# A selective-scan and router kernel on eight cores: PSUM copies of later tiles one slot later, router weights scaled on ScalarE

## The chip, the cores and the metric

The kernel runs on all eight cores of one Trainium2 chip (two dies of four cores). The metric is the device time of the slowest core, in microseconds. The program is the same on every core; only the data differ. Three runs of the kernel before gave 1629.6, 1629.99 and 1631.57 us; the median is 1629.99 us.

## The reference

The layer computes, for `x` of shape (4, 2048, 4096), with `xn = layernorm(x)`:

```python
xp = xn @ x_proj_w.T                       # 128 dt inputs, 16 B, 16 C
dt = softplus(xp[:, :128] @ dt_proj_w.T + dt_proj_b)
dA = exp(dt[..., None] * -exp(A_log));  dBx = dt[..., None] * B * xn[..., None]
h  = dA_t * h + dBx_t;  y_t = sum_n h * C_t        # scan over 2048 steps, 16 states
attn = y + D * xn
scores = softmax(xn @ router_weight.T + router_bias)      # 64 experts
w = the 8 largest scores of a token, zero elsewhere
ffn = xn * w.sum() + w @ expert_bias
out = x + attn + ffn
```

Each core takes one of the four batch entries and one half (2048) of the 4096 channels.

## The kernel before, in words

**Chunks, groups and slots.** The 2048 steps are cut into NK = 4 chunks of 512. Within a chunk the 2048 channels are NDC = 16 groups of 128. For a group the 16 states are taken in 8 pairs, so a chunk is 128 slots and the whole is NQ = 512 slots. `q` counts the slots from 0 to 511, and `j = q % 8` is the place in the group. In slot q:

- TensorE spreads dt*x times B into the PSUM tile `be` (pe_b, line 460, 16 matmuls; one slot ahead) and adds the products with C of slot q - 2 into `acc` (pe_s, line 489, 16 matmuls);
- ScalarE makes two tiles exp(dt*A) (act_exp, line 676). It may run up to three slots ahead of VectorE, since `ring` holds three such pairs;
- VectorE scans both states (dve_scan, line 799); it needs the two exps and `be`;
- GpSimd multiplies the pair by C (pool_c, line 881), and once in each group forms dt*x (pool_u, line 868, behind j = 2) and the first part of the output (pool_f, line 892, behind j = 6).

Once in each group come a matmul for dt (j = 1, drained by act_dt, lines 646 and 649, at j = 3), four transposes of dt*x (j = 4, drained by act_ut, line 655, at j = 6) and the add of `acc` on VectorE (dve_fin, line 806, inside slot j = 2).

**The next chunk's tokens, prepared meanwhile.** The 512 tokens of a chunk are four tiles r of 128 tokens. The tiles of the first chunk are prepared ahead of slot 0 (the prelude). Those of the other chunks are prepared during the chunk before: tile c of four starts 27 slots after tile c - 1 (FS = 27), and `ph` counts the slots since its start. By hand, each engine's program says what it does behind its slot's main work at which `ph`:

- 0 to 7: layer norm statistics on VectorE (line 742, 0.67 us each); 9 to 19: the rest of the norm on ScalarE (act_chain, act_norm, line 555);
- 12 to 26, even: TensorE transposes 512 channels into the PSUM tile `scr` (pe_tr, line 390); 14 to 28, even: ScalarE copies them out (act_ev, lines 568 and 573); 15 to 30: TensorE projects them (pe_pj, line 410);
- 32 to 38: router and transposes. ScalarE copies the projection out at 32 (act_xp). VectorE takes the 8 largest logits at 33 (dve_mx), ScalarE the exponentials and their sums at 35 (act_sm), then the token's mean, split into three parts, into columns 64 to 66 of `wdt` (act_mean). VectorE masks the exponentials and scales them into `wdt` at 35 (dve_w, lines 762 to 767). TensorE transposes `wdt` at 36 (pe_wt, line 428), ScalarE copies it out at 38 (act_wt, lines 626 and 628), and SyncE sends one row of it on at 40.

So tile c has its ph 35 in slot 35, 62, 89 and 116 of the chunk. The last chunk (k = 3) prepares nothing. In the last eight slots of each other chunk ScalarE also builds the next chunk's diagonal matrices (act_diag, line 637, eight instructions in each slot).

**Order.** Every engine runs its instructions in the order written. `scr` is one PSUM bank which all of dt, ut, tr, xt2 and wt share. scratch_order() lists their uses in TensorE's order; before each use TensorE waits until ScalarE has drained all uses ahead of it (pe_scr). In one slot TensorE does pe_b(q + 1), pe_s(q - 2), dt or ut, and then the tiles' work in the order of c. ScalarE does act_exp(q), act_dt, act_ut, act_diag, and then the tiles' work in that order. Where two tiles are under way, both have work in one slot: tile c at ph and tile c + 1 at ph - 27.

## Time and profile before

| what | value |
|---|---|
| median of three runs | 1629.99 us |
| the profiled execution's own time | 1632.59 us |
| its span, slowest core (core 4) | 1630.9 us |
| spans of the eight cores | 1624.4 to 1630.9 us |
| mean granted TensorE clock, core 4 | 0.968 |
| four transposes of a tile (L390) / one transpose of `wdt` (L428), on TensorE | 0.66 / 0.32 us |
| busy: VectorE / TensorE / GpSimd / ScalarE | 1420.1 / 1374.3 / 1366.7 / 1071.4 us |

Busy time is the time in which an engine has an instruction at work. The granted clock is a share of TensorE's full speed of 2.4 GHz: 1.00 is the upper of its two levels, 0.50 the lower, 1.2 GHz. The profile's times count from the first instruction of the slowest core. Instructions of one engine overlap at their ends by some 0.1 us, so a chain of them is read from start to start.

### The profile page before, as it was taken

Reading aid. Unit: us, or ns where it says so; the run is one execution under the profiler, and the core shown is the slowest. Engines: PE = TensorE matmul, PEld = TensorE weight load, DVE = VectorE, ACT = ScalarE, POOL = GpSimd, SP = SyncE. Lnnn points to the kernel's source line nnn. Section 1 sums busy time; section 2 is a strip of 40 time slices with the busy share of each in tenths; the row PEclk is TensorE's granted clock in tenths of the full one; section 3 lists DMA queues with packets and bytes.
Section 4 is the critical chain, followed back from the end, with each engine's and each line's share of the span. In section 5 each row is a group of like instructions: output and inputs, shape, how many; then the busy total and the mean of one; then the engine's idle time right before and its main releaser. Section 6 shows DMA issues by size and latency. Waiting matters only on the chain.

```text
span 1630.9 us, 50484 instructions; the slowest of 8 cores (1624.4 to 1630.9 us)
## 1 busy us (share of the span) xinstructions
PE 1374.3 (84%) x18512; PEld 959.6 (59%) x18576; DVE 1420.1 (87%) x1401; ACT 1071.4 (66%) x2330; POOL 1366.7 (84%) x651
## 2 busy tenths in 40 slices
PE   0557989898987899989897898989899788888887
PEld 0445656565665666656565565656566566666664
DVE  4558898989898999989888989898989899999997
ACT  2555767676777767676768676767676855555553
POOL 1017988797988988888898898979798899999998
PEclk9879999999999999999999999999999999999999
DMA  7665322222225322323234322222121411111110
GB/s 250 160 156 148 79 67 66 73 60 86 60 86 140 65 83 52 99 47 92 54 95 105 74 60 80 59 86 61 41 60 32 143 41 41 41 41 41 40 35 15
DMA packets 124036, 126.90 MB, mean 78 GB/s; under 512 B 75346, under 2 KB 108754, under 8 KB 121554
## 3 DMA queue, kind: packets, MB, share of 16 engines
q1 hardware_dynamic: 123794, 123.66, 29.3%
q8 instruction: 153, 2.51, 0.7%
q14 instruction: 89, 0.73, 0.2%
HBM read 89.80 MB, written 33.82 MB: 76 GB/s over the span
## 4 chain that ended last, share of the span: by engine, by line
PE 43%; issue 17%; ACT 14%; DVE 12%; POOL 7%; DMA 3%; another core or an unknown queue 1%; SPq 1%; ACTq 0%; POOLq 0%; DVEq 0%
PE be L460 17%; PE acc L489 15%; DVE ring L799 8%; ACT ring L676 6%; POOL ring L881 6%; PE scr L390 3%; PE fpj L410 3%; ACT bd L637 3%; DVE bns L742 2%; DMA xt_sb<-x 2%; PE acc L481 2%; PE scr L440 1%; POOL us L868 1%; PE acc L475 1%
## 5 line engine op out<-in xcount | busy, mean ns | idle before, releaser
L799 DVE TENSOR_TENSOR_SCAN ring<-ring,hst,be 128x512 f32<-128x512 f32 x1024 | 1241.7, 1263 | 136.3 <-PE be L460 64.8
L881 POOL TENSOR_TENSOR ring<-ring,crep 128x1024 f32<-128x1024 f32 x512 | 1203.3, 2373 | 154.3 <-DVE ring L799 151.0
L676 ACT ACTIVATE ring<-dts,a_neg 128x512 f32<-128x512 f32 x1024 | 674.3, 711 | 52.0 <-DVE ring L799 51.8
L460 PE MATMUL be<-bd,uts 64*128 64x128 f32 x8192 | 610.8, 290 | 73.5 <-DVE ring L799 65.7
L460 PEld LDWEIGHTS be<-bd,uts 64*128 64x128 f32 x8192 | 513.9, 192 | 205.5 <-issue 204.7
L489 PE MATMUL acc<-ring,idf 64*64 64x256 f32 x8192 | 566.5, 392 | 36.1 <-POOL ring L881 30.0
L489 PEld LDWEIGHTS acc<-ring,idf 64*64 64x64 f32 x8192 | 280.2, 134 | 166.6 <-issue 57.6
L410 PE MATMUL fpj<-wcat,xn 128*128 128x224 bf16 x512 | 90.6, 271 | 43.3 <-ACT stg L573 34.8
L568 ACT ACTIVATE xn<-scr 128x512 bf16<-128x512 f32 x96 | 57.1, 594 | 104.1 <-PE fpj L410 94.4
L868 POOL TENSOR_TENSOR us<-dts,xnt 128x512 f32<-128x512 f32 x64 | 82.5, 1288 | 38.0 <-ACT dts L649 30.4
L661 ACT ACTIVATE hst<-ring 128x2 f32<-128x2 f32 x384 | 75.7, 197 | 54.0 <-DVE ring L799 53.9
L646 ACT ACTIVATE dts<-scr,bvec_sb 128x512 f32<-128x512 f32 x64 | 43.9, 686 | 96.5 <-remote 95.8
L655 ACT ACTIVATE uts<-scr 128x512 f32<-128x512 f32 x64 | 38.1, 595 | 100.6 <-PE scr L440 100.6
L410 PEld LDWEIGHTS fpj<-wcat,xn 128*128 128x128 bf16 x512 | 43.5, 101 | 82.7 <-issue 78.5
L742 DVE BATCH_NORM_STATS2 bns<-xt_sb 128x6 f32<-128x512 f32 x112 | 73.9, 670 | 17.1 <-DMA xt_sb<-x 17.1
L390 PE MATMUL scr<-idf,xt_sb 128*128 128x128 f32 x384 | 62.4, 285 | 26.4 <-ACT dts L646 15.7
L892 POOL TENSOR_TENSOR f<-wsb,xnp 128x512 f32<-128x512 f32 x64 | 81.9, 1279 | 0.0
L390 PEld LDWEIGHTS scr<-idf,xt_sb 128*128 128x128 f32 x384 | 40.3, 141 | 56.0 <-issue 56.0
L555 ACT ACTIVATE xt_sb<-xt_sb,mom 128x1024 f32<-128x1024 f32 x56 | 68.6, 1230 | 0.1
L637 ACT ACTIVATE bd<-id,bnat 128x64 f32<-128x64 f32 x192 | 48.3, 342 | 6.5 <-PE be L460 6.5
L806 DVE TENSOR_TENSOR f<-acc,f 128x512 f32<-128x512 f32 x64 | 43.0, 672 | 7.0 <-PE acc L489 6.2
L440 PE MATMUL scr<-idf,us 128*128 128x128 f32 x256 | 42.8, 291 | 7.2 <-POOL us L868 6.3
(78 smaller groups left out, 480.3 us busy)
## 6 DMA issues: line engine op xcount, KB each, us to landing
xt_sb<-x SPq DMA_DIRECT2D x14, 2048.0 KB, 10.6
xns<-stg SPq DMA_DIRECT2D x128, 128.0 KB, 2.6
xnt<-xns SPq DMA_DIRECT2D x64, 256.0 KB, 3.6
crep<-bcs SPq DMA_DIRECT2D x32, 512.0 KB, 4.9
xnp<-xns SPq DMA_DIRECT2D x128, 128.0 KB, 3.1
out<-f SPq DMA_DIRECT2D x128, 128.0 KB, 2.6
ring<-wcat SPq DMA_DIRECT2D x4, 896.0 KB, 15.9
bd<-x SPq DMA_DIRECT2D x1, 2048.0 KB, 30.7
```

The lines of the kernel that those rows point to most:

```text
L390: ti = T.transpose(out[:, m * 128 : (m + 1) * 128], xt_of(r)[:, (4 * i + m) * 128 : (4 * i + m + 1) * 128], idf[:])
L410: mi = T.matmul(fpj[:, 0:224], half(xn16, i & 1)[:, m * 128 : (m + 1) * 128], wc3[:, dc, :], start=(dc == 0), stop=False, skip_group_check ...
L460: mi = T.matmul(be[q & 1][:, h * 512 + c * 128 : h * 512 + (c + 1) * 128], half(uts, g & 1)[h * 64 : h * 64 + 64, c * 128 : (c + 1) * 128] ...
L489: mi = T.matmul(acc[h * 64 : h * 64 + 64, ch * 512 : ch * 512 + HT], idf[ch * 64 : ch * 64 + 64, ch * 64 : ch * 64 + 64], half(hC[q % 5], ...
L637: ai = A.activation(diag_of(j, c).rearrange("p (t n) -> p n t", n=2)[:, i, :], id64[:], AF.Copy, bias=0.0, scale=bnat[:, col : col + 1])
L661: A.activation(hst[:, dc * N + 2 * j : dc * N + 2 * j + 2], pair(hE[q % 3])[:, :, TB - 1], AF.Copy, bias=0.0, scale=1.0).then_inc(a_he, 1)
L676: A.activation(half(aE[q % 3], i), half(dts, g & 1), AF.Exp, bias=0.0, scale=a_neg[:, n : n + 1]).then_inc(a_ex, 1)
L742: vi = V.bn_stats(bns[:, m * 6 : m * 6 + 6], xt_of(r)[:, m * 512 : (m + 1) * 512])
L799: V.tensor_tensor_scan(half(hE[q % 3], i), half(aE[q % 3], i), be[q & 1].rearrange("p (t n) -> p n t", n=2)[:, i, :], hst[:, n : n + 1], O ...
L868: G.tensor_tensor(half(us, g & 1).rearrange("p (c h t) -> p h c t", c=NTT, h=2), half(dts, g & 1).rearrange("p (h c t) -> p h c t", c=NTT, ...
L881: G.tensor_tensor(hC[q % 5], hE[q % 3], crep[:, j * 1024 : (j + 1) * 1024], Op.mult).then_inc(g_c, 1)
L892: G.tensor_tensor(pair(half(f1, g & 1)), wsb[:, (k & 1) * HT : (k & 1) * HT + HT].unsqueeze(1).to_broadcast([128, 2, HT]), pair(half(xnp, ...
```

## The change

Four things are changed.

- act_ev of a later tile moves from the even ph 14 to 28 to the odd ph 15 to 29, and inside its slot from behind act_dt, act_ut and act_diag to directly behind act_exp. The DMAs that send its copy on move from ph 16 to 22 to ph 17 to 23.
- dve_w keeps two reciprocals and the masking product; the weight sum (line 766) and the scaling (line 767) become two ScalarE instructions in a new act_w at ph 37. One wait of VectorE on itself goes. dve_w moves from ph 35 to 36.
- pe_wt moves from ph 36 to 39, act_wt from 38 to 41, and the two DMAs behind it from 40 and 41 to 43 and 44. pe_wt waits for act_w alone.
- act_mean moves from ph 35 to ph 24. In the prelude act_w stands before the last of the four act_ev of the next tile, and for the last tile between act_mean and act_wt.

```diff
--- before.py
+++ after.py
@@ -54,7 +54,7 @@
                     add(("tr", r, ph // 2 - 6))
                 if ph == 33:
                     add(("xt2", r))
-                if ph == 36:
+                if ph == 39:
                     add(("wt", r))
     return use
 
@@ -165,7 +165,7 @@
     a_ex, a_he, a_dt, a_scr = sem("a_ex"), sem("a_he"), sem("a_dt"), sem("a_scr")
     a_st, a_n, a_xp, a_sm, a_db = sem("a_st"), sem("a_n"), sem("a_xp"), sem("a_sm"), sem("a_db")
     a_ev0, a_set, a_e1 = sem("a_ev0"), sem("a_set"), sem("a_e1")
-    a_md, a_ml = sem("a_md"), sem("a_ml")
+    a_w, a_ml = sem("a_w"), sem("a_ml")
 
     v_sc, v_fin, v_mx, v_w = sem("v_sc"), sem("v_fin"), sem("v_mx"), sem("v_w")
     v_set, v_bn0, v_ev0, v_loc = sem("v_set"), sem("v_bn0"), sem("v_ev0"), sem("v_loc")
@@ -350,7 +350,7 @@
             if q >= 2 and (q - 2) // NJ % NDC == NDC - 1 and (q - 2) // NJ + 1 < NG:
                 sp_reload((q - 2) // NJ // NDC + 1, (q - 2) % NJ)
             for r, ph in slots(q):
-                if 16 <= ph < 24 and ph % 2 == 0:
+                if 17 <= ph < 25 and ph % 2 == 1:
                     sp_spill(r, ph // 2 - 8)
                 if r == NTT and ph == 9:
                     sp_x(r + 1)
@@ -358,9 +358,9 @@
                     sp_x(r + 2)
                 if ph == 37:
                     sp_bc(r)
-                if ph == 40:
+                if ph == 43:
                     sp_wr(r)
-                if ph == 41 and r % NTT == NTT - 1:
+                if ph == 44 and r % NTT == NTT - 1:
                     sp_ws(r // NTT)
         sp_out(NG - 1)
         SY.wait_ge(l_out[0], 32 * (NG // 2))
@@ -422,8 +422,7 @@
         T.transpose(scr[0:32, 128:256], xpn_of(r)[:, 128:160], idf[:]).then_inc(p_scr, 1)
 
     def pe_wt(r):
-        T.wait_ge(v_w, r + 1)
-        T.wait_ge(a_md, r + 1)
+        T.wait_ge(a_w, r + 1)
         pe_scr(("wt", r))
         T.transpose(scr[0:97, 0:128], wdt[:], idf[:]).then_inc(p_scr, 1)
 
@@ -532,7 +531,7 @@
                     pe_pj(r, (ph - 15) // 2, (ph - 15) % 2)
                 if ph == 33:
                     pe_xt2(r)
-                if ph == 36:
+                if ph == 39:
                     pe_wt(r)
         for q in range(NQ - LAG, NQ):
             pe_s(q)
@@ -616,7 +615,14 @@
         A.activation(mh16[:, 1:2], wdt[:, NE + 1 : NE + 2], AF.Copy, bias=0.0, scale=1.0).then_inc(a_ml, 1)
         A.wait_ge(a_ml, 4 * r + 4)
         A.activation(wdt[:, NE + 2 : NE + 3], mh16[:, 1:2], AF.Identity, bias=wdt[:, NE + 1 : NE + 2],
-                     scale=-1.0).then_inc(a_md, 1)
+                     scale=-1.0)
+
+    def act_w(r):
+
+        A.wait_ge(v_w, r + 1)
+        A.activation(wdt[:, 0:NE], e64[:], AF.Copy, bias=0.0, scale=smx[:, 11:12])
+        A.activation(wdt[:, 96:97], smx[:, 10:11], AF.Identity, bias=smx[:, 12:13],
+                     scale=smx[:, 11:12]).then_inc(a_w, 1)
 
     def act_wt(r):
         k, c = divmod(r, NTT)
@@ -689,6 +695,8 @@
             if r >= 1:
                 act_xp(r - 1)
             for p in range(4):
+                if r >= 1 and p == 3:
+                    act_w(r - 1)
                 act_ev(r, 2 * p)
                 if r + 1 < NTT:
                     act_norm(r + 1, p)
@@ -703,6 +711,7 @@
         act_sm(NTT - 1)
         act_dt(0)
         act_mean(NTT - 1)
+        act_w(NTT - 1)
         act_wt(NTT - 1)
         act_ut(0)
         A.wait_ge(v_set, 2)
@@ -710,6 +719,9 @@
         for q in range(NQ):
             g, j = divmod(q, NJ)
             act_exp(q)
+            for r, ph in slots(q):
+                if 15 <= ph < 31 and ph % 2 == 1:
+                    act_ev(r, ph // 2 - 7)
             if j == 3 and g + 1 < NG:
                 act_dt(g + 1)
             if j == 6 and g + 1 < NG:
@@ -721,15 +733,16 @@
                     act_chain(r)
                 if ph in (10, 13, 16, 19):
                     act_norm(r, (ph - 10) // 3)
-                if 14 <= ph < 30 and ph % 2 == 0:
-                    act_ev(r, ph // 2 - 7)
                 if ph == 32:
                     act_xp(r)
+                if ph == 24:
+                    act_mean(r)
                 if ph == 35:
                     act_xt2(r)
                     act_sm(r)
-                    act_mean(r)
-                if ph == 38:
+                if ph == 37:
+                    act_w(r)
+                if ph == 41:
                     act_wt(r)
 
 
@@ -751,20 +764,17 @@
         if r >= 1:
             V.wait_ge(v_w, r)
         V.max(smx[:, 0:8], lg).then_inc(v_loc, 1)
-        V.wait_ge(v_loc, 4 * r + 1)
+        V.wait_ge(v_loc, r + 1)
         V.tensor_scalar(smx[:, 8:9], smx[:, 0:1], -1.0, None, Op.mult).then_inc(v_mx, 1)
 
     def dve_w(r):
         lg = xpn_of(r)[:, 160:224]
         V.wait_ge(a_sm, r + 1)
         if r >= 1:
-            V.wait_ge(p_scr, filled(("wt", r - 1)))
-        V.reciprocal(smx[:, 11:12], smx[:, 9:10]).then_inc(v_loc, 1)
-        V.scalar_tensor_tensor(e64[:], lg, smx[:, 7:8], e64[:], Op.is_ge, Op.mult).then_inc(v_loc, 1)
-        V.reciprocal(smx[:, 12:13], mo(r, 5)).then_inc(v_loc, 1)
-        V.wait_ge(v_loc, 4 * r + 4)
-        V.scalar_tensor_tensor(wdt[:, 96:97], smx[:, 10:11], smx[:, 11:12], smx[:, 12:13], Op.mult, Op.add)
-        V.tensor_scalar(wdt[:, 0:NE], e64[:], smx[:, 11:12], None, Op.mult).then_inc(v_w, 1)
+            V.wait_ge(a_w, r)
+        V.reciprocal(smx[:, 11:12], smx[:, 9:10])
+        V.reciprocal(smx[:, 12:13], mo(r, 5))
+        V.scalar_tensor_tensor(e64[:], lg, smx[:, 7:8], e64[:], Op.is_ge, Op.mult).then_inc(v_w, 1)
 
     def dve_ev(r, i):
         n = 8 * r + i
@@ -854,7 +864,7 @@
                     dve_bn(r, ph)
                 if ph == 33:
                     dve_mx(r)
-                if ph == 35:
+                if ph == 36:
                     dve_w(r)
         dve_fin(NG - 1)
 

```

## Rows read from the trace of the kernel before

**Rows 1.** The page's part 4, the chain that ended last, by engine.
```profile
PE 43%; issue 17%; ACT 14%; DVE 12%; POOL 7%; DMA 3%; another core or an unknown queue 1%; SPq 1%; ACTq 0%; POOLq 0%; DVEq 0%
```

**Rows 2.** Windows: chunks 1 and 3. Columns: stretch, length, engines' busy time (count), clock, DMA.
```profile
508.60:897.80 389.20, 343.12 (x4632) 236.46 (x4647) 350.34 (x336) 276.30 (x637) 339.56 (x161) 0.97 0.31 77
...
1287.00:1623.20 336.20, 297.72 (x4337) 210.39 (x4349) 316.34 (x272) 191.42 (x302) 334.77 (x160) 1.00 0.16 39
```

**Rows 3.** Groups by line, VectorE, 200 to 1300 us: busy, mean ns, idle before.
```profile
L766 DVE SCALAR_TENSOR_TENSOR wdt<-smx 128x1 f32<-128x1 f32 x12 | 25.1, 2095 | 1.3
L767 DVE TENSOR_SCALAR wdt<-e,smx 128x64 f32<-128x64 f32 x12 | 6.2, 515 | 0.0
```

**Rows 4.** Timeline of chunk 1, tile 1, slots 62 to 68: start, duration, instruction [idle before].
```profile
695.99 0.14 DVE L762 RECIPROCAL smx<-smx 128x1 f32<-128x1 f32 x1
696.04 0.27 DVE L763 SCALAR_TENSOR_TENSOR e<-xpn,smx,e 128x64 f32<-128x64 f32 x1
696.22 2.37 POOL L881 TENSOR_TENSOR ring<-ring,crep 128x1024 f32<-128x1024 f32 x1 [1.09 <-DVE ring L799]
...
696.49 2.12 DVE L766 SCALAR_TENSOR_TENSOR wdt<-smx 128x1 f32<-128x1 f32 x1
...
698.53 1.33 DVE L767 TENSOR_SCALAR wdt<-e,smx 128x64 f32<-128x64 f32 x1
...
702.37 2.08 PE L460 MATMUL be<-bd,uts 64*128 64x128 f32 x16 [1.82 <-DVE ring L799]
...
714.55 1.28 DVE L799 TENSOR_TENSOR_SCAN ring<-ring,hst,be 128x512 f32<-128x512 f32 x1 [0.54 <-PE be L460]
```

**Rows 5.** Timeline, chunk 1, the same places of tiles 0, 2 and 3.
```profile
614.43 0.14 DVE L762 RECIPROCAL smx<-smx 128x1 f32<-128x1 f32 x1
...
628.39 2.56 DVE L799 TENSOR_TENSOR_SCAN ring<-ring,hst,be 128x512 f32<-128x512 f32 x2
...
780.07 0.14 DVE L762 RECIPROCAL smx<-smx 128x1 f32<-128x1 f32 x1
...
798.31 1.28 DVE L799 TENSOR_TENSOR_SCAN ring<-ring,hst,be 128x512 f32<-128x512 f32 x1 [0.25 <-POOL ring L881]
...
860.88 0.85 DVE L763 SCALAR_TENSOR_TENSOR e<-xpn,smx,e 128x64 f32<-128x64 f32 x1
...
870.25 2.03 ACT L637 ACTIVATE bd<-id,bnat 128x64 f32<-128x64 f32 x8 [2.17 <-PE be L460]
```

**Rows 6.** Windows, columns as in rows 2: stretches behind tiles 0 and 1.
```profile
619.70:623.10 3.40, 3.29 (x28) 2.61 (x32) 3.27 (x3) 2.37 (x6) 3.29 (x2) 0.51 0.00 0
701.60:708.40 6.80, 6.03 (x52) 4.50 (x56) 5.42 (x5) 2.86 (x6) 5.81 (x3) 0.50 0.14 35
```

**Rows 7.** Timeline: the pace of one slot on TensorE, ScalarE and VectorE.
```profile
858.82 1.16 PE L460 MATMUL be<-bd,uts 64*128 64x128 f32 x16
...
859.13 0.19 ACT L661 ACTIVATE hst<-ring 128x2 f32<-128x2 f32 x1
...
859.91 1.09 PE L489 MATMUL acc<-ring,idf 64*64 64x256 f32 x16
860.46 0.19 ACT L661 ACTIVATE hst<-ring 128x2 f32<-128x2 f32 x1
...
1299.06 11.80 DVE L799 TENSOR_TENSOR_SCAN ring<-ring,hst,be 128x512 f32<-128x512 f32 x10
```

**Rows 8.** Groups by line, ScalarE, whole span, columns as in rows 3.
```profile
L555 ACT ACTIVATE xt_sb<-xt_sb,mom 128x1024 f32<-128x1024 f32 x56 | 68.6, 1230 | 0.1
...
L646 ACT ACTIVATE dts<-scr,bvec_sb 128x512 f32<-128x512 f32 x64 | 43.9, 686 | 96.5 <-remote 95.8
...
L637 ACT ACTIVATE bd<-id,bnat 128x64 f32<-128x64 f32 x192 | 48.3, 342 | 6.5 <-PE be L460 6.5
...
L626 ACT ACTIVATE wd<-scr 67x128 bf16<-67x128 f32 x16 | 4.3, 271 | 27.2 <-PE scr L428 27.1
```

**Rows 9.** Waits, whole span: who waited for whom, us in total, times, longest.
```profile
ACT xn L568 <- PE fpj L410: 94.4, 66, 2.9
```

## The prediction

> **What bounds the kernel now.** I read the chain by engine first. It is spread: PE 43%, issue 17%, ACT 14%, DVE 12% [rows 1]. No engine alone is the bound, so I went to windows by chunk, and there the reader is to see that chunk 1, which prepares the next chunk's tiles, takes 389.2 us and the last, which prepares none, 336.2 us [rows 2]. In the last chunk POOL is busy 334.8 of 336.2 us: that is the floor. In chunk 1 POOL is busy 339.6, DVE 350.3 and PE 343.1 of 389.2 us: about 39 us of it belong to places where engines wait for each other in turn. The groups by line name one such place: L766, a single column per partition, takes 2095 ns on average, and L767 515 ns [rows 3]. The timeline shows why. L763 started at 696.04 and took 0.27; POOL's product started at 696.22 for 2.37 us; L766 started at 696.49 and ended at 698.61, with POOL's product (698.59); L767 then took 1.33 [rows 4]. So VectorE's weight code stands behind a GpSimd instruction, and the next scan begins 3.7 us behind the last one.
>
> The Trainium skill's page "SBUF — State Buffer", section "Who interferes with whom", says that a VectorE instruction with two inputs in SBUF shares a port pair with GpSimd, and that whoever starts first holds it to the end of its instruction. The durations above agree.
>
> Behind these stalls TensorE runs at half clock: granted 0.50 for 3.4 us behind tile 0 and for 6.8 us behind tile 1 [rows 6], and in the same way behind tile 2, after it had idled in the stall (its be matmuls then took 2.08 us against 1.16 [rows 4, 7]). That makes nine such stretches in three chunks.
>
> **The change, part by part.** Pace of one slot: scans 2.36 us (11.80 for ten, five slots), be to acc 1.09 and acc as much, ScalarE's hst and two exps 1.33 (859.13 to 860.46) [rows 7]. Norm piece 1.15, dt drain 1.3, wt drain 0.55 (twice 271 ns), the new act_w 0.45 (its first instruction is like L637, 342 ns unpipelined, some 0.25 in a row) [rows 8].
>
> *VectorE, what is left.* Two reciprocals and L763: I take 0.35 us, plus its wait for POOL. Bounds: 0.27 with POOL free [rows 4], 0.85 where it started against a running product and came in at its end [rows 5], and 2.4 if it starts just behind a product, as L766 does. Now L762 starts at the scans' end, less the 0.08 by which instructions overlap, L763 0.05 later and POOL's product 0.18 behind L763 [rows 4]; one more reciprocal ahead moves L763 by 0.05 to 0.08, still before POOL by about 0.1. Where POOL is at work already (slot 35's scans were not lengthened), its product ends about 0.14 after the scans do, and L763 comes in there. I take 0.40 for tiles 0 to 2 and 0.93 for tile 3.
>
> *A new wait.* act_w at a tile's slot 37 waits for VectorE's slot 36. ScalarE may be three slots ahead, so it stands there some 3 us and loses its lead. Queued behind act_w: the next tile's norm piece, the exps of slot 38 on, and the wt drain at 41. Count from the end of slot 36's scans, t = 0, tile 0: act_w ends 0.9, norm 2.05, exps of slot 38 3.4 (first at 2.7), ut drain 3.9, slot 39 5.2, slot 40 6.5, norm 7.65, slot 41 9.0, wt drained 9.55. The scans of slot 37 end at 2.75, so VectorE loses at most 0.1 to ScalarE.
>
> *A new place where TensorE waits.* In slot 39 TensorE now does wt and right behind it the next tile's first transposes, and these need `scr` drained by act_wt, which ScalarE reaches in its slot 41. TensorE: the scans of slot 38 end at 5.1, then be and acc to 7.4, wt with its gap to 8.2; it waits to 9.65: 1.4 us for tile 0, 0.9 to 1.0 for tiles 1 and 2 (tile 3 has no successor). Four transposes (0.66 us in the table) and be make slot 41's be ready at 11.5; its scan starts at 11.6.
>
> *Sum by tile,* from the end of the slot-35 scans (L762's start plus 0.08, L763's plus 0.03) to the first scan of slot 41:
> - Tile 0: before 614.5 to 629.65 (the second scan of the pair that starts at 628.39), 15.1 us [rows 5]; after 2.36 + 11.6 = 14.0. Gain 1.1.
> - Tile 1: before 696.07 to 714.55, 18.5 us [rows 4]; after, with the dt drain before slot 41, 2.36 + 12.4 = 14.8. Gain 3.7.
> - Tile 2: before 780.15 to 798.31, 18.15 us [rows 5]; after 2.97 (slot 36 holds the fin add) + 11.5 = 14.5. Gain 3.7.
> - Tile 3: before, from slot 35's end at 860.9 to the first diagonal at 870.25, 9.35 us [rows 5]; after 2.36 + 0.93 + 2.36 (slot 118) + 1.1 (be) + 0.15 = 6.9. Gain 2.4. But act_wt now falls in slot 122 of the chunk, among the diagonals, where ScalarE paces the slots (2.03 us of L637 beside 1.33): minus 0.55. Net 1.9.
>
> Together 10.4 us in a chunk, 31.2 in three. TensorE's position counts since from there (ph 14 on) it paces the slots: be ends just ahead of the scan.
>
> *act_ev one slot later.* It ends ScalarE's waits for TensorE, 94.4 us in 66 [rows 9], but these hid behind ScalarE's lead: no time. It can cost: at four places in a chunk the transposes stand one slot before dt or ut, and `scr` is drained up to 0.3 us late: 0 to 3.6 us, I take 1.2. If the freed lead did matter, it would gain (rival C). *act_mean at 24*: about 1 us of small instructions in a slot where the lead covers them; without that cover 9 x 1 us. The DMAs moved (spills, two sends) go by SyncE, whose queue runs ahead of VectorE by two slots; their data are wanted 8 slots and more later: 0; if a send held up the C reloads at the chunk's end, 1 to 2 us a chunk.
>
> *Prelude.* Its four dve_w meet no product of POOL's by the order of the program, so the gain is small, and act_w stands ahead of an act_ev for which TensorE soon asks, and ahead of the last wt, on which the first sends hang. 4 x 0.45 = 1.8 at most, 0 at least; I take 1.2. Clock: the new 1.4 us idle of TensorE at tile 0 may bring a half-speed stretch of 3.4 us, a loss of 1.7 in each chunk; I take 1.5 in all.
>
> 31.2 - 1.2 - 1.2 - 1.5 = 27.3 us off. The profiled execution took 1632.59 us (span 1630.9), 2.6 over the median of the runs, 1629.99. Off the median: 1602.7, rounded to 1603.
>
> **Rivals.**
> - *A. TensorE stays cold.* At the three new waits it idles in every chunk, and windows at 0.50 follow as now. A window of 3.4 to 6.8 us at half speed in a stretch that TensorE paces costs 1.7 to 3.4. Nine of them: 15 to 30 us back, 1618 to 1633, middle 1622. For it: the idles are 0.9 to 1.4 us long in a region already loosely filled. Against: what brought the fall before was a stall of 3.7 us on VectorE, with 1.82 us of it seen as one wait of TensorE's [rows 4].
> - *B. The masking product takes L766's place.* L763 too has two SBUF inputs. If one more reciprocal makes it start behind POOL's product, it takes 2.4 us, act_w, in order behind it, holds ScalarE 2 us longer, and the wt drain and the transposes come 2 us later. Per chunk 0.9 - 1.7 - 1.7 + 0.1 = 2.4 gained; but the cold stretches stay (1.7 + 3.4 + 3.4), which makes 6.1 lost: 18 us slower with the prelude's 1.2, about 1648. It decides from a start of L763 over 0.15 us behind the scans' end, with POOL idle before. Against: the order of starts now leaves 0.1 us.
>  By the skill's rule (same page and section) L763 contends as L766 did, and the start alone decides; the trace agrees at 860.88 (0.85 us).
> - *C. ScalarE's freed waits count.* With 94.4 us of waits gone, dt and ut are drained sooner where TensorE stands for them, and act_w's loss of lead heals at once. If TensorE's waits at the three new places vanish (1.4 + 0.9 + 0.9) a chunk, and as much elsewhere: 10 to 15 us more, 1590.
> - *D. It does nothing:* the stall only passes to POOL's queue. POOL is 50 us from full in chunk 1 [rows 2], so hardly.
>
> **How the numbers follow.** Forecast 0.62, A 0.18, B 0.07, C 0.11, D 0.02. The forecast's own range is 1596 to 1612. From 1591 to 1624 all but about 0.17 is held. A difference under 0.2% (3.3 us) is about what a measurement of this kernel can't tell from no change. Faster: forecast, C and most of A, 0.89. Same: 0.04 (A's end and D). Slower: 0.07 (B).
>
> **What would show it.** L763 near 0.3 to 0.5 us at tiles 0 to 2 and under 1 at tile 3, L766's form gone from VectorE, chunks 0 to 2 near 379 us each and chunk 3 unchanged at 336. act_w with an idle of some 3 us before it, released by VectorE. TensorE's transposes at ph 12 waiting for act_wt about 1 to 1.5 us, nine times. Windows of half clock only at the chunks' starts. It would be wrong if L763 took 2 us (B), if half-clock stretches stand behind tiles 0 to 2 (A), or if the exps of slot 38 released scans by over 0.5 us (the lost lead costs more than I took).

## The result and the profile after

Four runs of the changed kernel gave 1613.55 to 1617.22 us, median 1616.41; four of the kernel before gave a median of 1630.78. The ratio is 0.9901, with a 95% interval of 0.9873 to 0.9929: 16 us faster by the ratio, 14.4 by the medians. The forecast was 27.3 off. The sign was right. 1616.41 us lies above the forecast's own range, 1596 to 1612, and inside the 1591 to 1624 that held all but 0.17 of the chances; a little under half of the gain is missing. Runs in which the cores of one die had a lower clock are left out everywhere; experiment 2 keeps two of its five runs for that reason.

The profiled execution took 1613.55 us (span 1612.0, core 6), 19.0 less than that of before. Its chain by engine, the page's part 4, answers [rows 1]; it is as spread as before, with GpSimd up from 7% to 10%:

```profile
PE 39%; issue 19%; ACT 13%; DVE 13%; POOL 10%; DMA 3%; SPq 1%; POOLq 0%; DVEq 0%; ACTq 0%
```

The windows of chunks 1, 2 and 3 (columns as in [rows 2]):

```profile
499.72:884.52 384.80, 343.78 (x4649) 233.88 (x4648) 339.61 (x329) 279.49 (x645) 339.65 (x161) 0.99 0.31 78
884.50:1266.90 382.40, 342.08 (x4648) 232.93 (x4647) 339.83 (x328) 279.51 (x645) 339.61 (x161) 0.99 0.27 68
1266.90:1600.86 333.96, 300.49 (x4341) 210.01 (x4338) 316.86 (x272) 191.81 (x302) 332.53 (x158) 1.00 0.17 41
```

Chunk 1 is at 384.8 us, from 389.2; the forecast was near 379. The last chunk is unchanged but for the window's edges. The difference lies in the chunks that prepare tiles, so these were read slot by slot.

What was to go is gone. The groups by line, VectorE and ScalarE, 200 to 1300 us (busy, mean ns, idle before), answer [rows 3]:

```profile
L777 DVE SCALAR_TENSOR_TENSOR e<-xpn,smx,e 128x64 f32<-128x64 f32 x12 | 4.8, 403 | 0.0
...
L623 ACT ACTIVATE wdt<-e,smx 128x64 f32<-128x64 f32 x12 | 4.2, 348 | 28.4 <-DVE e L777 28.4
```

The masking product, now line 777, is, with two reciprocals, what is left on VectorE: 403 ns on average, 264 at the least, 773 at the most. Tile 1 of chunk 1, the place of [rows 4], in the timeline:

```profile
690.97 0.27 DVE L777 SCALAR_TENSOR_TENSOR e<-xpn,smx,e 128x64 f32<-128x64 f32 x1
691.05 1.31 POOL L902 TENSOR_TENSOR f<-wsb,xnp 128x512 f32<-128x512 f32 x1
...
691.15 2.45 DVE L809 TENSOR_TENSOR_SCAN ring<-ring,hst,be 128x512 f32<-128x512 f32 x2
```

L777 starts 0.08 us before GpSimd's instruction, and the next scan starts 0.18 us behind L777. The stall of 3.7 us is gone.

### Where the difference lies

I laid the starts of the scans of both kernels beside each other, core 4 before and core 6 after, and grouped the change of each slot's length by place. All is worked out from the two traces, in us:

```
                                  chunk 0  chunk 1  chunk 2    sum   forecast
four tiles (slots 20-72, 76-120)    -10.6     -9.8    -10.9  -31.3      -32.7
slots 17-19 and 73-75                +2.0     +3.3     +2.6   +8.0        0
slots 121-127                        +0.7     +2.3     +2.2   +5.2       +1.7
other slots of the chunk             -3.5     -0.2     -0.4   -4.1        0
start of the first scan, and tail                              +3.3       +1.2
new half-clock stretch at tile 0, late drains              (above)       +2.7
together                                                      -18.9      -27.3
```

The forecast column adds up to 27.1, since the prediction rounded 10.35 us a chunk to 10.4. One core of each kernel is compared here, each kernel's slowest. As means over all eight cores of the two executions the tiles' slots changed by -30.4 us, slots 17 to 19 and 73 to 75 by +8.1, slots 121 to 127 by +4.2, the other slots by -2.0, start and tail together by -0.1, and the span by -20.3. So the first three rows hold on every reading, and the +3.3 of start and tail is the choice of cores: the first scan starts at 113.8 to 117.7 us in the eight cores before (mean 115.4) and at 113.1 to 117.1 after (mean 115.1).

The tiles gave nearly what was forecast, tile by tile in chunk 2: 1.13, 3.62, 3.72 and 2.45 us against 1.1, 3.7, 3.7 and 2.4. What is missing lies mostly in two groups of slots that the forecast had put at nothing, or nearly.

**Slots 17 to 19.** The timeline of the kernel after in chunk 2, core 6:

```profile
924.93 0.59 ACT L572 ACTIVATE stg<-scr 128x512 f32<-128x512 f32 x1
...
929.77 0.58 ACT L572 ACTIVATE stg<-scr 128x512 f32<-128x512 f32 x1
...
930.28 1.28 POOL L902 TENSOR_TENSOR f<-wsb,xnp 128x512 f32<-128x512 f32 x1
...
931.63 2.03 SPq L296 DMA_DIRECT2D xnp<-xns  x2
...
933.75 2.27 SPq L242 DMA_DIRECT2D xns<-stg  x4
...
937.11 0.60 ACT L572 ACTIVATE stg<-scr 128x512 f32<-128x512 f32 x1 [2.29 <-DMA xns<-stg]
...
937.85 0.38 PE L432 MATMUL scr<-xp,dtw 128*128 128x512 bf16 x1 [1.60 <-ACT stg L572]
...
939.77 2.45 DVE L809 TENSOR_TENSOR_SCAN ring<-ring,hst,be 128x512 f32<-128x512 f32 x2 [1.24 <-PE be L459]
```

Read it upward. The scan waits for `be`, `be` stands behind the dt matmul, the dt matmul waits for `scr`, and `scr` waits for the third copy into `stg`. The copy waits 2.29 us for the send of the first copy, which was made at 924.93 and sent only at 933.75. Between them stands the load of `xnp` (L296): it waits for GpSimd's L902, which ends at 931.56, and the program of SyncE is run in its order. At ph 16 the send stood in the slot ahead of that load; at ph 17 it stands behind it.

**Slots 121 to 127.** The end of chunk 2 in the timeline, core 6, and one window (columns as in [rows 2]):

```profile
1243.66 2.01 ACT L643 ACTIVATE bd<-id,bnat 128x64 f32<-128x64 f32 x8
...
1245.83 0.27 ACT L634 ACTIVATE bc<-scr 1x128 f32<-1x128 f32 x1
...
1246.25 0.59 PE L432 MATMUL scr<-xp,dtw 128*128 128x512 bf16 x1 [3.17 <-ACT bc L634]
...
1246.76 2.08 PE L459 MATMUL be<-bd,uts 64*128 64x128 f32 x16
...
1246.70:1253.50 6.80, 6.80 (x61) 4.56 (x60) 2.45 (x2) 5.47 (x15) 5.37 (x3) 0.55 0.67 201
```

The transpose of `wdt` has filled `scr`; its copy stands behind eight diagonals; dt, next to use `scr`, waits 3.17 us. From the end of that wait TensorE is at half clock, 0.55 granted over 6.8 us, with `be` at 2.08 us instead of 1.16. Slots 121 to 127 took 24.35 us before and 26.5 now. The wait alone isn't what costs: it is there, with 3.17 us, in all three chunks of this core, but in chunk 0, where the half clock lasted 3.4 us and not 6.8, the slots took 25.1. In the eight cores and three chunks they took 25.0 to 25.2 us wherever it lasted 3.4, and 26.1 to 26.6 wherever it lasted 6.8.

**The waits** (whole span) show the rest of the change's traces:

```profile
ACT xn L567 <- PE fpj L410: 6.2, 12, 0.8
...
ACT wdt L623 <- DVE e L777: 28.4, 12, 3.1
PE scr L390 <- ACT bc L634: 10.9, 9, 1.4
```

The wait of [rows 9] fell from 94.4 to 6.2 us. ScalarE's stand at act_w and TensorE's nine waits for the copy of `wt` are new, both about the size forecast.

### The profile page after: what moved, and what is told of

Same layout as the page of the kernel before. It is cut to its first block, busy times and chain, and to the rows that moved or that the text cites. A ratio compares the mean times of both kernels' runs of the same rounds, so it can differ in the third digit from the quotient of the medians.

```text
span 1612.0 us, 50532 instructions; the slowest of 8 cores (1601.0 to 1612.0 us)
## 1 busy us (share of the span) xinstructions
PE 1381.2 (86%) x18576; PEld 951.9 (59%) x18576; DVE 1387.4 (86%) x1369; ACT 1082.5 (67%) x2362; POOL 1366.3 (85%) x651
## 4 chain that ended last, share of the span: by engine, by line
PE 39%; issue 19%; ACT 13%; DVE 13%; POOL 10%; DMA 3%; SPq 1%; POOLq 0%; DVEq 0%; ACTq 0%
PE be L459 15%; PE acc L488 13%; DVE ring L809 9%; POOL ring L891 8%; ACT ring L682 5%; PE scr L390 3%; PE fpj L410 3%; DVE bns L755 2%; ACT bd L643 2%; DMA xns<-stg 2%; DMA xt_sb<-x 2%; PE acc L480 1%; POOL us L878 1%; PE scr L439 1%; ACT xt_sb L554 1%
## 5 line engine op out<-in xcount | busy, mean ns | idle before, releaser
L459 PE MATMUL be<-bd,uts 64*128 64x128 f32 x8192 | 601.6, 287 | 50.0 <-DVE ring L809 47.4
L459 PEld LDWEIGHTS be<-bd,uts 64*128 64x128 f32 x8192 | 505.4, 189 | 191.9 <-issue 190.7
L902 POOL TENSOR_TENSOR f<-wsb,xnp 128x512 f32<-128x512 f32 x64 | 82.5, 1289 | 0.0
```

The costliest lines, as they stand in the source:

```text
L459: mi = T.matmul(be[q & 1][:, h * 512 + c * 128 : h * 512 + (c + 1) * 128], half(uts, g & 1)[h * 64 : h * 64 + 64, c * 128 : (c + 1) * 128] ...
L902: G.tensor_tensor(pair(half(f1, g & 1)), wsb[:, (k & 1) * HT : (k & 1) * HT + HT].unsqueeze(1).to_broadcast([128, 2, HT]), pair(half(xnp, ...
```

## The experiments

Ratios are against the kernel before, run beside it on the same chip (medians there: 1630.09 in the first group, 1631.6 in the second, 1631.22 in the third, 1633.83 in the fourth). Comparisons between groups go by ratios, in us of 1630.8.

### 1. The sends back in their slot

```diff
-                if 17 <= ph < 25 and ph % 2 == 1:
+                if 16 <= ph < 24 and ph % 2 == 0:
                     sp_spill(r, ph // 2 - 8)
```

> The changed kernel with only the spill DMAs put back from ph 17 to 23 to ph 16 to 22. Theory S: at tile 0 the spill of piece 0 had moved from slot 16 to slot 17, behind the two xp loads that wait for pool_f; it landed late, the stg copy of piece 2 waited 2.3 us for it and with it the drain of scr, dt and TensorE. So the wait of the stg copy for the spill goes, slot 18 falls back from 4.3 to 3.0 us and slots 74 and 75 lose 0.6 us: 2.3 us a chunk, about 6 us off the changed kernel's 1616, to 1610. Rival R: it is the copy itself, one slot later, that drains scr late: then nothing changes, 1616.

Measured: 1603.98 us, ratio 0.9843 (0.9827 to 0.9858). The same place in its timeline, core 6:

```profile
917.50 0.59 ACT L572 ACTIVATE stg<-scr 128x512 f32<-128x512 f32 x1
...
918.17 0.93 SPq L242 DMA_DIRECT2D xns<-stg  x2
...
922.34 0.58 ACT L572 ACTIVATE stg<-scr 128x512 f32<-128x512 f32 x1
...
922.85 1.28 POOL L902 TENSOR_TENSOR f<-wsb,xnp 128x512 f32<-128x512 f32 x1
...
924.20 1.99 SPq L296 DMA_DIRECT2D xnp<-xns  x2
...
926.28 1.10 SPq L242 DMA_DIRECT2D xns<-stg  x2
...
927.30 0.59 ACT L572 ACTIVATE stg<-scr 128x512 f32<-128x512 f32 x1
```

The send leaves 0.08 us behind its copy, ahead of the load of `xnp`; the third copy waits for nothing; slots 17 to 19 take 9.19 us as before (10.85 in the kernel after). That one line of the change cost 9.5 us by the ratios, 12.4 by the medians. In the mean of the eight cores the span fell by 8.5 us, and these slots by 8.6. It was more than the 6 us expected. In the changed kernel five of the eight cores also fell to half clock at slot 18 of chunk 1, and slots 17 to 19 took 12.9 to 14.9 us there; with the sends back no core does.

### 2. The queue's order or the slot

```diff
         for q in range(NQ):
             g, j = divmod(q, NJ)
+            for r, ph in slots(q):
+                if 17 <= ph < 25 and ph % 2 == 1:
+                    sp_spill(r, ph // 2 - 8)
             if j == 0 and g + 1 < NG:
                 sp_xn(g + 1)
```

(and the same two lines taken away further down)

> The kernel after, with the spills left at the odd ph 17 to 23, but issued at the head of SyncE's slot, ahead of the loads and stores of that slot. In the run with the spills back at ph 16 to 22 the kernel took 1603.98 us against 1616.4. Theory 1 (queue order): what made them late is that at two places in a chunk they stood behind the load of xnp, which waits for GpSimd; ahead of it they leave as soon as the copy is made, and the time is the same 1604 us, 1602 to 1606, with slot 18 of a chunk back from 4.3 to 3.0 us and slot 75 back to 3.3. Theory 2 (the slot itself): a send one slot later is too late for the buffer that the third copy wants, wherever it stands in its slot: the time stays at 1612 to 1617 and slot 18 at 4 us or more.

Measured: 1603.59 and 1605.44 us, against 1631.6; an interval isn't to be had from two. It is theory 1: the slot is the same as in the changed kernel, only the place in SyncE's order differs, and the loss is gone. In its profile slot 18 took 2.97 us.

### 3. The copies back as well

```diff
-            for r, ph in slots(q):
-                if 15 <= ph < 31 and ph % 2 == 1:
-                    act_ev(r, ph // 2 - 7)
...
+                if 14 <= ph < 30 and ph % 2 == 0:
+                    act_ev(r, ph // 2 - 7)
```

(behind act_norm, and the sends at ph 16 to 22)

> The changed kernel with the PSUM copies and their spills both put back to the even ph and behind act_dt and act_ut, so that only the router part of the change is left. Theory S: the later copies gave nothing but the late spill, so this equals the kernel with the spills alone put back: 1610, though ScalarE waits for TensorE's projections again by some 90 us in all. Rival C: ScalarE's freed waits count, above all behind act_w where it has lost its lead: then it is slower than with the spills alone put back, by 3 us or more, 1613 to 1618.

Measured: 1605.12 us, ratio 0.9849 (0.9831 to 0.9866), the same as experiment 1. ScalarE's wait for fpj is back at 82.8 us in 66, and costs nothing that shows. Rival C of the prediction, that these waits count, falls.

### 4. That part alone, on the kernel before

The kernel before with the copies at the odd ph behind act_exp and the sends at ph 17 to 23, nothing else (the diff's lines of act_ev and sp_spill).

> The kernel before with the PSUM copies and their spills moved as in the change, and nothing else of it. Theory S: two delayed places a chunk (slots 18 and 74 or 75), 1.3 to 1.7 and 0.3 to 0.6 us: 2.3 us a chunk, some 5 to 7 us slower than before, 1636. Rival: the copies one slot later gain by themselves (ScalarE's 94 us of waits go): equal or faster than 1630.

Measured: 1643.61 us, ratio 1.0097 (1.0065 to 1.0129). The first part of the change, as made, is a loss of 16 us by itself. That is more than the 5 to 7 us expected, and more than the 9.5 that experiment 1 gives back. But these are times of the slowest core. In the mean of the eight cores the span is 8.3 us longer than before, close to the 8.5 that experiment 1 takes away: slots 17 to 19 and 73 to 75 take 10.5 more, the tiles' slots 2.2 less. On the slowest core TensorE is at half clock at slot 18 of chunks 1 and 2, which it is in no core before. Why the slowest cores lie further from the mean here (1641.1 against 1636.6 us; 1630.9 against 1628.3 before) is open.

### 5. The copy of wt ahead of the diagonals

```diff
             if g % NDC == NDC - 1 and g + 1 < NG:
+                if j == 2:
+                    act_wt(NTT * (g // NDC + 1) + NTT - 1)
                 act_diag(g // NDC + 1, j)
...
-                if ph == 41:
+                if ph == 41 and r % NTT != NTT - 1:
                     act_wt(r)
```

> The changed kernel with only tile 3's act_wt moved, within slot 122 of the chunk, from behind that slot's diagonals to ahead of them. Theory D: the step at the chunk's end (slot 122 takes 5.6 us) comes from TensorE's dt matmul, which stands behind wt in the order of scr and waits 3.17 us for it to be drained, 2.0 us of that for the eight diagonal instructions. So dt starts some 2 us sooner, slots 122 and 123 together lose about 2 us, and 1.5 to 2.2 us a chunk come off: 1610 to 1612. Rival: ScalarE's own load paces these slots (3.23 us each), the order inside the slot doesn't matter: 1616.

Measured: 1615.1 us, ratio 0.9907 (0.989 to 0.9925): no gain, where 1610 to 1612 was expected. Slots 121 to 127 went from 26.5 to 24.94 us, all that was expected there (the dt matmul now waits 1.26 us, not 3.17). But its slowest core took 13.45 us for slots 17 to 19 in chunk 1 and 13.46 in chunk 2, where the slowest core of the changed kernel took 11.97 and 10.85: 4.1 us more there, against 1.6 won at the ends of each of these chunks. Other cores of the changed kernel have such values too, so this says where the slowest cores differ and not that one caused the other; experiment 9 tests the same edit with the sends out of the way.

### 6. A later masking product

```diff
         V.reciprocal(smx[:, 12:13], mo(r, 5))
+        for m in (24, 25, 26):
+            V.reciprocal(smx[:, m : m + 1], mo(r, 5))
         V.scalar_tensor_tensor(e64[:], lg, smx[:, 7:8], e64[:], Op.is_ge, Op.mult).then_inc(v_w, 1)
```

> The kernel after, with three more reciprocals of one column (0.05 to 0.08 us each, to columns that nothing reads) ahead of the masking product, so that the product starts about 0.2 us later: 0.25 us behind the scans' end instead of 0.03, and so behind the start of GpSimd's product, which came 0.11 behind it. Rival B of the prediction, order of starts decides: the masking product goes from a median of 0.29 us to 2.1 to 2.4 us at the tiles where GpSimd had been idle, ScalarE's act_w and the copies behind it come 2 us later, and the kernel takes 1625 to 1640 us. Other theory, the order of starts doesn't matter for so small a tile: the product stays under 0.9 us everywhere and only the twelve times 0.2 us are added: 1616 to 1620 us.

Measured: 1635.21 us, ratio 1.0024 (1.0014 to 1.0035): 20 us slower than the changed kernel, all of the gain and more. The timeline of tile 0 in chunk 2, core 0 (by the single records the second product of GpSimd's pair starts at 1010.41):

```profile
1008.09 4.68 POOL L893 TENSOR_TENSOR ring<-ring,crep 128x1024 f32<-128x1024 f32 x2
...
1010.22 0.27 DVE L778 RECIPROCAL smx<-mom 128x1 f32<-128x1 f32 x3
1010.40 2.45 DVE L779 SCALAR_TENSOR_TENSOR e<-xpn,smx,e 128x64 f32<-128x64 f32 x1
...
1012.77 2.44 DVE L811 TENSOR_TENSOR_SCAN ring<-ring,hst,be 128x512 f32<-128x512 f32 x2
...
1012.95 0.35 ACT L623 ACTIVATE wdt<-e,smx 128x64 f32<-128x64 f32 x1 [5.09 <-DVE e L779]
```

Three more reciprocals (0.27 us in all, the next instruction 0.18 behind their start) turned 0.3 us into 2.45. Per chunk the product took 2.45, 1.25, 2.37 and 0.60 us at the four tiles; at tile 1 it is short because GpSimd is then at L904, the first part of the output, which takes 1.27. On core 4, in chunk 1, the same instruction started 0.009 us before GpSimd's (both show as 610.24) and was not held:

```profile
610.24 0.27 DVE L779 SCALAR_TENSOR_TENSOR e<-xpn,smx,e 128x64 f32<-128x64 f32 x1
...
610.24 2.49 POOL L893 TENSOR_TENSOR ring<-ring,crep 128x1024 f32<-128x1024 f32 x1
```

Rival B is real, and the two starts decide. The line between is not quite their order. Of the 24 products at tile 0 (three chunks, eight cores) three were not held, each with its start 0.009 us ahead of GpSimd's; the 21 held ones started between 0.009 us ahead and 0.07 behind.

### 7. One input instead of two

```diff
-        V.scalar_tensor_tensor(wdt[:, 96:97], smx[:, 10:11], smx[:, 11:12], smx[:, 12:13], Op.mult, Op.add)
+        V.tensor_scalar(wdt[:, 96:97], smx[:, 10:11], smx[:, 11:12], smx[:, 12:13], Op.mult, Op.add)
```

(on the kernel before)

> The kernel before, with line 766 written as a tensor_scalar (one SBUF column in, two per-partition scalars) in place of a scalar_tensor_tensor with two SBUF columns in; the result is the same. If what cost L766 2.1 us was its form with two inputs, started behind GpSimd's product, it now takes 0.15 to 0.3 us. Then either L767 (one 64-column input, 515 ns on average, 1.33 us where it came in behind L766) is free as well, nine stalls of 3.7 us shrink by some 2 us and the kernel takes 1605 to 1615 us; or L767 takes over the wait, at 2 us and more, and the time stays at 1627 to 1632. If any VectorE instruction that starts under GpSimd's product waits, L766 itself stays at 2.1 us.

Measured: 1620.06 us, ratio 0.9935 (0.9915 to 0.9955), between the two accounts. Groups by line, VectorE, 200 to 1300 us, to be held against [rows 3], and tile 1 in chunk 2:

```profile
L767 DVE TENSOR_SCALAR wdt<-e,smx 128x64 f32<-128x64 f32 x12 | 23.2, 1937 | 0.0
...
L766 DVE TENSOR_SCALAR wdt<-smx 128x1 f32<-128x1 f32 x12 | 3.3, 273 | 1.3
...
1075.81 2.37 POOL L881 TENSOR_TENSOR ring<-ring,crep 128x1024 f32<-128x1024 f32 x1 [1.08 <-DVE ring L799]
...
1076.08 0.27 DVE L766 TENSOR_SCALAR wdt<-smx 128x1 f32<-128x1 f32 x1
1076.27 1.95 DVE L767 TENSOR_SCALAR wdt<-e,smx 128x64 f32<-128x64 f32 x1
...
1078.13 1.27 POOL L892 TENSOR_TENSOR f<-wsb,xnp 128x512 f32<-128x512 f32 x1
```

L766 with one input runs freely under the product (0.27 us). L767, which also has one input, takes over the wait: 1.94 us, to the product's end. Most of the gain comes from tile 1, some 8 of the 11.5 us by which the four tiles' slots shrank on core 4: before, L767 started as L766 ended and was held a second time, 1.33 us, behind L892 [rows 4]; now it is held once. So two inputs were not the whole reason, and my prediction's sentence on them was too narrow.

The Trainium skill's page "VectorE: DVE Perf Modes", section "Mode 2×_2P — use both read ports for one tensor", says that a tensor_scalar from and to SBUF may read its one tensor through both read ports; the Trainium skill's page "SBUF — State Buffer", section "Who interferes with whom", says that such an instruction can contend with GpSimd, as one with two inputs does. The 64-column L767 at 1.94 us agrees; the one-column L766 at 0.27 us ran without a wait.

### 8. act_w one slot later

```diff
-                if ph == 37:
+                if ph == 38:
                     act_w(r)
```

> The kernel after with act_w one slot later, at ph 38, alone. It takes away ScalarE's stand of some 3 us at act_w (28.4 us in 12 there; in the run of three edits 2.7 in 6) and leaves the transposes of the next tile behind the copy of wt at 41. If the lead that ScalarE lost at act_w cost nothing, as the nine waits of TensorE for that copy suggest (10.9 us in the kernel after, 10.1 in the run of three edits), the time stays at 1614 to 1618 us. If the lost lead was what I had mis-sized, 1605 to 1611 us.

Measured: 1609.44 us, ratio 0.9868 (0.985 to 0.9886): 5 us off the changed kernel by the ratios, 7 by the medians. The expectation that the lost lead costs nothing was wrong. The timeline of tile 0 in chunk 2, core 6, first the changed kernel, then this one:

```profile
994.07 0.30 DVE L777 SCALAR_TENSOR_TENSOR e<-xpn,smx,e 128x64 f32<-128x64 f32 x1
...
994.47 0.35 ACT L623 ACTIVATE wdt<-e,smx 128x64 f32<-128x64 f32 x1 [2.77 <-DVE e L777]
...
995.00 1.23 ACT L554 ACTIVATE xt_sb<-xt_sb,mom 128x1024 f32<-128x1024 f32 x1
...
996.23 1.32 ACT L682 ACTIVATE ring<-dts,a_neg 128x512 f32<-128x512 f32 x2
...
997.24 7.13 DVE L809 TENSOR_TENSOR_SCAN ring<-ring,hst,be 128x512 f32<-128x512 f32 x6 [0.51 <-ACT ring L682]
...
1003.70 0.63 PE L390 MATMUL scr<-idf,xt_sb 128*128 128x128 f32 x4 [1.40 <-ACT bc L634]
...
1005.68 3.62 DVE L809 TENSOR_TENSOR_SCAN ring<-ring,hst,be 128x512 f32<-128x512 f32 x3 [1.30 <-PE be L459]
```

```profile
992.49 0.27 DVE L777 SCALAR_TENSOR_TENSOR e<-xpn,smx,e 128x64 f32<-128x64 f32 x1
...
992.68 9.47 DVE L809 TENSOR_TENSOR_SCAN ring<-ring,hst,be 128x512 f32<-128x512 f32 x8
...
994.12 0.34 ACT L623 ACTIVATE wdt<-e,smx 128x64 f32<-128x64 f32 x1
...
1001.24 0.63 PE L390 MATMUL scr<-idf,xt_sb 128*128 128x128 f32 x4 [1.13 <-ACT bc L634]
...
1003.21 3.62 DVE L809 TENSOR_TENSOR_SCAN ring<-ring,hst,be 128x512 f32<-128x512 f32 x3 [1.06 <-PE be L459]
```

With ScalarE standing at act_w, slot 37 takes 2.94 us from the start of its scans to that of slot 38's, instead of 2.36. Without, the scans run through. TensorE's wait for the copy of `wt` changes little (1.40 to 1.13 at tile 0, not at all at tiles 1 and 2).

### 9. Experiments 1 and 8 together, and with 5

> The kernel after with the spills back at ph 16 to 22 (-12.4 us alone) and act_w at ph 38 (-7.0 us alone: ScalarE's exponentials no longer hold up the scan of slot 38 by 0.59 us), nothing else. If the two losses are separate places, they add: 1596 to 1599 us. Together with the last tile's copy of wt ahead of its diagonals they gave 1599.0, so then that third edit is worth nothing, or less. If the spills' late landing and the lost lead are one loss seen twice, 1601 to 1604 us.

Measured: 1601.47 us, ratio 0.9805 (0.9788 to 0.9821). From the changed kernel 15.7 us by the ratios; singly they gave 9.5 and 5.4. They add: two places. (The kernel before took 1633.83 us beside this run, so 1601.47 is 1599.0 in us of 1630.8, the edge of the 1596 to 1599 expected.) The traces agree: with act_w moved alone, slot 18 still takes 5.3 to 6.6 us on core 6; with both edits it takes 2.97, and slot 37 takes 2.36.

With the edit of experiment 5 on top:

> The kernel after with three edits: the spills back at ph 16 to 22 (1604 us by itself), the last tile's copy of wt ahead of the eight diagonals in its slot (about 1.6 us a chunk at the chunk's end, of which nothing was seen in the time by itself), and act_w one slot later, at ph 38, so that ScalarE stands for VectorE only 0.5 us instead of some 3 and keeps one slot of lead. If the lead that ScalarE loses at act_w is what TensorE waits for at the nine transposes (1.2 us each), these waits shrink to under 0.5 us: 1604 less 5 for the chunks' ends and less 3 to 9: 1590 to 1597 us. If act_wt's own slot (41) sets them, act_w's move gives nothing and they stay at 1.2: 1597 to 1601 us. If the copy of wt ahead of the diagonals only makes other waits: 1602 to 1606.

Measured: 1598.99 us, ratio 0.981 (0.9793 to 0.9827), the same as without it. ScalarE's stand at act_w is gone (2.7 us in 6), TensorE's nine waits are as they were (10.1 us). The copy ahead of the diagonals is worth nothing that the ratios show; in the mean of the eight cores slots 121 to 127 are 2.6 us shorter in all and the tiles' slots 1.6 longer.

### 10. The transpose of wdt one slot earlier

To experiment 9's two edits:

```diff
-                if ph == 39:
+                if ph == 38:
                     pe_wt(r)
...
-                if ph == 41:
+                if ph == 40:
                     act_wt(r)
```

(and in scratch_order)

> The kernel after with the spills back at ph 16 to 22 (1604 us by itself), act_w at ph 38, TensorE's transpose of wdt at ph 38 instead of 39 and ScalarE's copy of it at ph 40 instead of 41. The transpose no longer stands right ahead of the next tile's first four (one slot between), and the last tile's copy comes in slot 121, ahead of the slots in which it stood behind eight diagonals. If these two places are what the change lost beside the spills (9 times 1.2 us and about 2 us at each chunk's end), the kernel takes 1590 to 1598 us. If act_w at ph 38 now makes TensorE stand for act_w in the same slot (ScalarE does it only after its two exponentials), the transpose holds up the be of the next slot: 1603 to 1612 us.

Measured: 1589.32 us, ratio 0.975 (0.9733 to 0.9767): 41 us faster than before, 25 faster than the changed kernel. Against experiment 9 the transpose's place gives 9 us. Not all of that is the tiles': the last tile's copy moves to slot 121, where it no longer holds up dt, and in the mean of the eight cores slots 121 to 127 lose 2.6 us and the tiles' slots 6.6. The window of chunk 2 on core 3, and the next tile's first transposes:

```profile
868.30:1242.80 374.50, 340.49 (x4649) 232.05 (x4648) 339.46 (x329) 280.45 (x645) 339.11 (x161) 1.00 0.26 70
...
983.58 0.66 PE L390 MATMUL scr<-idf,xt_sb 128*128 128x128 f32 x4
```

They no longer wait: the transpose of `wdt` stands in slot 38 and they in slot 39, and ScalarE drains `scr` in the time that TensorE spends on the slot's `be` and `acc` between the two.

With the last tile's copy ahead of the diagonals of slot 121:

> The fastest kernel so far (spills back, act_w and the transpose of wdt at ph 38, the copy of wt at ph 40: 1589.3 us) with one more edit: for the last tile of a chunk the copy of wt stands ahead of the eight diagonals of its slot (121). If the copy behind the diagonals still holds up TensorE at the chunk's end (slot 121 took 3.68 us there, slot 123 5.04), some 1 to 1.5 us a chunk come back: 1585 to 1587.5 us. If the diagonals themselves pace these slots and the copy only trades places with them, the time stays at 1588 to 1591.

Measured: 1592.2 us, ratio 0.9747 (0.9732 to 0.9762), the same: 1589.5 in us of 1630.8. Slots 121 to 127 take 24.93 us against 24.93 to 25.07. That fits the second account, that the diagonals pace them.

## Why the prediction was half right

- *The stall and what is left of it.* Right. L777 took 0.26 to 0.33 us at tiles 0 to 2 and 0.76 to 0.77 at tile 3 (0.40 and 0.93 taken, with the reciprocals), and the four tiles gave 31.3 of the 32.7 us.
- *act_w.* Partly right. ScalarE stood there 2.7 to 3.1 us at tiles 0 and 1 as said, and 2.0 and 1.8 at tiles 2 and 3. The step failed in "so VectorE loses at most 0.1 to ScalarE": it took the first exponential's end as the scan's start. Counted from the end of slot 36's scans (994.04), that exponential ended at 2.9 and the scan began at 3.2, not 2.75: the loss is 0.58 at slot 38. That is over the 0.5 us that the prediction had named as a sign of being wrong. It is no part of the missing gain, though: the end of the same reckoning, slot 41's scan at 11.6, was met (11.64), because ScalarE's queue behind act_w, and with it the transposes at 9.66 (9.65 taken), set it. Experiment 8 shows what the whole stand is worth, 5 us; the prediction had it in its sums by tile and didn't see that one slot would save it.
- *Where TensorE waits.* Right in place and count, and in size at tiles 0 and 1. The nine waits are 1.4, 0.85 and 1.4 us at tiles 0, 1 and 2 of each chunk (1.4, then 0.9 to 1.0 forecast), 10.9 in all. Experiment 10 shows that they were the largest single price in the tiles' part: one slot of distance gives back 9 us, some 6.6 of them here and the rest at the chunk's end.
- *The sends.* Wrong, and the largest part of the miss. I took 0, because SyncE's queue runs ahead and the data are wanted 8 slots later. But the first thing wanted was not the data; it was the buffer `stg`, by the third copy, two slots behind the send. And a queue that runs ahead is held by whatever waits in front: a send moved past a load that waits for GpSimd waits too. Measured: 8.0 us in the slots of core 6, 9.5 by the ratios. The late drains that I had priced at 1.2 show no price of their own: with the sends out of the way the copies cost the same at either ph (1604 and 1605 us, experiments 1 and 3).
- *The chunk's end.* Mis-sized. I counted ScalarE's 0.55 us among the diagonals. Experiments 9 and 10, with 24.93 us against 24.35 before, show just that 0.58. The order of `scr` puts dt behind the transpose, and its wait of 3.17 us with the half clock behind it made the step 2.2 in chunks 1 and 2, 0.7 in chunk 0.
- *Clock.* The half-clock stretches behind tiles 0 to 2 are mostly gone and none came at tile 0's new wait; they came at slot 122, and in some cores at 18. I had looked for them at the idle I had priced, and they stood behind two that I had not. The prediction's sign, half clock at the chunks' starts only, did not come.
- *Prelude.* Not shown. The first scan starts 2.4 us later when the slowest cores are compared (1.2 taken, bound 1.8), but 0.3 earlier in the mean of the eight, whose starts lie 4 us apart. The same holds for the 3.5 us that chunk 0 gained in slot 5: that slot took 2.9 to 8.5 us in the cores before and 3.1 to 5.4 after. No experiment looked at either.
- *Rivals.* A, the cold TensorE: 1616 lies close to its near end, but its cause is not the one named: no half clock stood behind the new waits of tile 0, the stretches at slot 18 went with the sends' delay, and those at slot 122 stand behind dt's wait. B is a mechanism shown in experiment 6 at 1635 us, not 1648 (its own terms, 6.1 a chunk and 1.2, add up to 19.5 and not 18); it did not come about here, by a margin of 0.08 to 0.11 us at tiles 1 and 2. At tiles 0 and 3 L777 started under a running product and came in at its end. C fell in experiment 3.

## What to carry to other kernels

When a DMA is moved in an in-order queue, name what it now stands behind and what that waits for, and ask who wants its source buffer back, not only who wants its data. Between a fill of a shared scratch bank and the next fill leave one slot for the drain. A wait on an engine with a lead can still cost once it uses that lead up, so wait one slot later when the result isn't wanted yet.

## What the runs showed of the hardware that I had not expected

- A start 0.009 us ahead of GpSimd's kept the masking product at 0.27 us in three places; the 21 other starts in that place, from 0.009 ahead to 0.07 behind, made it 2.4 to 2.5 (experiment 6).
- One SBUF input is no protection: a 64-column tensor_scalar took 1.94 us under GpSimd's product, a one-column tensor_scalar 0.27 and one-column reciprocals 0.14 to 0.15 (experiment 7).
- TensorE's granted clock was 0.55 over the 6.8 us behind a single wait of 3.17 us at the chunk's end. Behind the same wait the half clock lasted 3.4 us in some chunks and 6.8 in others, and the chunk's end took 25.0 to 25.2 us or 26.1 to 26.6 with it.
- The time is that of the slowest core, and a part's price depends on it: the moved copies and sends cost 16 us alone and 9.5 inside the whole, but 8.3 and 8.5 in the mean of the eight cores.
